# Another PSUM bank for the turned maxima at an attention's opening, and another order on VectorE

## What was changed

At the opening the maxima of the first two sequences are turned into the first of the two row-score banks instead of the bank `pv`. TensorE's wait for all four low halves moves from ahead of that turn to ahead of the next projection. Since the turned maxima now stand in a row-score bank, the next row scores wait until ScalarE has copied them out. VectorE takes the second maximum (and value chunks 12 or 14) ahead of the low halves K1 and Q1.

```diff
--- before.py
+++ after.py
@@ -620,15 +620,14 @@
                 else:
                     pe.wait_ge(qk_lo_out, proj_n(n, 2 * c + 2))
                 if opening:
-                    pe.wait_ge(qk_lo_out, proj_n(n, 4))
-                    turn_maxima(n, c, pv_bank)
+                    turn_maxima(n, c, score_bank[0])
                     for j in (v_chunks - 4, v_chunks - 3):
                         pe.wait_ge(*v_out_by(values, j))
                 score_keys(n, 2 * c)
+                if opening or late or closing:
+                    pe.wait_ge(rows_out, visit_n(n, c) + 1)
                 if opening:
                     score_rows(*after)
-                if opening or late or closing:
-                    pe.wait_ge(rows_out, visit_n(n, c) + 1)
                 shift(n, 2 * c)
                 if late:
                     score_rows(*after)
@@ -644,8 +643,10 @@
                 if after is not None:
                     score_rows(after[0], after[1] + 1)
 
-            def project_visit(kind, n, c):
-
+            def project_visit(kind, n, c, opening):
+
+                if opening:
+                    pe.wait_ge(qk_lo_out, proj_n(n, 4))
                 project_qk(kind, n + 1, 2 * c)
                 pe.wait_ge(exped, step_n(n, 2 * c) + 1)
                 project_qk(kind, n + 1, 2 * c + 1)
@@ -666,7 +667,7 @@
             def visit(kind, n, c, values=None):
 
                 score_visit(n, c, (n, 2) if c == 0 else (n + 1, 0), values)
-                project_visit(kind, n, c)
+                project_visit(kind, n, c, values is not None and c == 0)
                 turn_maxima(*((n, 1) if c == 0 else (n + 1, 0)),
                             pv_bank if values is not None and c == 0 else score_t_bank[0])
                 if values is None or c == 1:
@@ -935,7 +936,7 @@
                 else:
                     begin_cross(L)
                 n = pair_n(L, kind, 0)
-                maxima_out(n, 0, pv_bank)
+                maxima_out(n, 0, score_bank[0])
                 visit(n, 0, 0, True, True, False)
                 visit(n, 0, 1, True, True)
                 with act.Fori(1, pairs - 1) as i:
@@ -1113,10 +1114,11 @@
                 norm_low(L, "self", 1)
                 maxima(n, 0)
                 v_out(L, "self", range(8, 12))
+                maxima(n, 1)
+                v_out(L, "self", range(12, 14))
                 qk_low(n, K1, True)
                 qk_low(n, Q1, True)
-                maxima(n, 1)
-                v_out(L, "self", range(12, 16))
+                v_out(L, "self", range(14, 16))
 
             def begin_cross(L):
                 n = pair_n(L, "cross", 0)
@@ -1129,10 +1131,10 @@
                 v_out(L, "cross", range(10, 12))
                 maxima(n, 0)
                 v_out(L, "cross", range(12, 14))
+                maxima(n, 1)
+                v_out(L, "cross", range(14, 16))
                 qk_low(n, K1, True)
                 qk_low(n, Q1, True)
-                maxima(n, 1)
-                v_out(L, "cross", range(14, 16))
 
             def attention(L, kind):
                 if kind == "self":
```

## What the kernel has to compute

```python
h = _layernorm(x, g1, b1)
x = _attention(h, h, wq1, wk1, wv1, wo1, bo1) + x
h = _layernorm(x, g2, b2)
x = _attention(h, cond, wq2, wk2, wv2, wo2, bo2) + x
...
attn = jnp.einsum('bqhd,bkhd->bhqk', q, k) * scale
attn = jax.nn.softmax(attn, axis=-1)
out = jnp.einsum('bhqk,bkhd->bqhd', attn, v)
```

## The kernel as it stood

| | |
|---|---|
| time, median of 3 runs | 602.84 us |
| the profiled execution's own time | 603.22 us |
| its span | 601.4 us |
| PE busy | 581.4 us (97%) |
| DVE (VectorE) busy | 438.2 us (73%) |
| ACT (ScalarE) busy | 319.4 us (53%) |
| TensorE's granted clock, mean | 0.999 |
| one maxima reduce on DVE, mean | 1208 ns |
| one low half (`qk_low`) on DVE, mean | 691 ns |
| one value copy on DVE, median | 680 ns |

### One profiled run, no edit

One profiled execution on the slowest core, in us unless ns is written; L12 is line 12 of the kernel. 1 busy time (PEld: TensorE's weight loads), 2 busy tenths in 40 slices (PEclk: granted clock), 3 DMA queues, 4 the chain that ended last, 5 costly groups with the idle time before them and its releaser, 6 DMA issues.

```text
span 601.4 us, 17540 instructions
## 1 busy us (share of the span) xinstructions
PE 581.4 (97%) x6877; PEld 455.9 (76%) x6877; DVE 438.2 (73%) x666; ACT 319.4 (53%) x481; POOL 333.6 (55%) x405
## 2 busy tenths in 40 slices
PE   5989999999989999999998999999998999999997
PEld 3767777779767777779877777777886777777886
DVE  6767887855777888754876888788466788878473
ACT  2656656641656656641465665665255665565242
POOL 5346766783266775684122567777624566766430
PEclk9999999999999999999999999999999999999999
DMA  5002322230002311241000132223200131121201
GB/s 193 1 3 68 84 72 62 52 110 19 1 1 64 87 47 38 48 120 27 1 2 1 32 90 68 68 58 95 58 2 1 26 82 38 36 50 40 56 1 36
DMA packets 33397, 29.10 MB, mean 48 GB/s; under 512 B 6384, under 2 KB 29936, under 8 KB 33328
## 3 DMA queue, kind: packets, MB, share of 16 engines
q1 hardware_dynamic: 32064, 27.28, 17.0%
q10 hardware_dynamic: 1184, 0.41, 0.3%
q0 software_dynamic: 80, 0.39, 0.2%
HBM read 10.76 MB, written 0.52 MB: 19 GB/s over the span
## 4 chain that ended last, share of the span: by engine, by line
PE 91%; DVE 6%; ACT 1%; DMA 1%; issue 1%
PE pv L601 18%; PE score_t L559 15%; PE score L681 10%; PE score_t L475 9%; PE score L544 7%; PE proj L475 7%; PE score_t L587 5%; PE score_t L480 5%; PE score_t L577 5%; PE proj L480 3%; DVE neg_wide L1077 2%; PE score_t L568 1%; PE proj L810 1%; PE pv L810 1%; PE score L475 1%; PE score L490 1%
## 5 line engine op out<-in xcount | busy, mean ns | idle before, releaser
L412 POOL TENSOR_TENSOR key_sum<-probs_t 128x512 f32<-128x512 f32 x128 | 163.1, 1286 | 112.5 <-ACT probs_t L880 112.5
L1077 DVE TENSOR_REDUCE neg_wide<-score 128x4 fp32r<-128x1024 f32 x128 | 154.7, 1208 | 62.9 <-PE score L544 62.9
L880 ACT ACTIVATE probs_t<-score_t 128x1024 f32<-128x1024 f32 x128 | 125.7, 1024 | 45.6 <-PE score_t L577 45.6
L601 PE MATMUL pv<-probs_t,v_sb 128*32 128x256 f32 x2048 | 122.3, 379 | 0.0
L1085 DVE RECIPROCAL inv_rows<-score_t 128x256 f32<-128x256 f32 x56 | 97.9, 1748 | 17.3 <-PE score_t L587 17.3
L891 ACT ACTIVATE heads_t<-pv 128x512 f32 (+1 forms) x64 | 38.2, 597 | 134.5 <-PE pv L601 134.5
L422 POOL TENSOR_TENSOR heads_t<-heads_t,inv_wide 128x512 f32 (+1 forms) x64 | 82.2, 1284 | 25.3 <-ACT heads_t L891 11.4
L601 PEld LDWEIGHTS pv<-probs_t,v_sb 128*32 128x32 f32 x2048 | 64.9, 110 | 33.4
L559 PE MATMUL score_t<-q_hi,k_lo 64*128 64x256 f32 x512 | 74.4, 283 | 5.5 <-DVE k_lo L1068 5.5
L559 PE MATMUL score_t<-q_hi,k_hi 64*128 64x256 f32 x512 | 73.5, 279 | 0.0
L559 PE MATMUL score_t<-q_lo,k_hi 64*128 64x256 f32 x512 | 73.3, 278 | 0.0
(11 more groups left out here) (137 smaller groups left out, 930.4 us busy)
## 6 DMA issues: line engine op xcount, KB each, us to landing
inv_wide<-inv_rows SPq DMA_DIRECT2D x256, 64.0 KB, 2.0
wq_raw<-in_wq_dram SPq DMA_DIRECT2D x8, 256.0 KB, 3.5
wo_sb<-in_wo_dram SPq DMA_DIRECT2D x32, 64.0 KB, 2.1
wv_raw<-in_wv_self_dram SPq DMA_DIRECT2D x4, 256.0 KB, 4.3
wk_raw<-in_wk_self_dram SPq DMA_DIRECT2D x4, 256.0 KB, 4.8
w_up_raw<-in_w_up_dram SPq DMA_DIRECT2D x4, 256.0 KB, 2.9
wv_raw<-in_wv_cross_dram SPq DMA_DIRECT2D x4, 192.0 KB, 2.6
wk_raw<-in_wk_cross_dram SPq DMA_DIRECT2D x4, 192.0 KB, 2.8
```

The costliest lines, as they stand in the source:

```text
L412: pool.tensor_tensor(key_sum[:, b], p[:, :, 0, :], p[:, :, 1, :], ALU.add).then_inc(key_summed, 1)
L601: m = nc.tensor.matmul(pv_bank[32 * j:32 * (j + 1), r * seq:(r + 1) * seq], v_sb[:, b * seq_tiles + kt, at:at + 32], probs_t[:, b, hh, kt, :],
L880: nc.scalar.activation(probs_t[:, b].rearrange("p h k q -> p (h k q)"), score_t[:, (b % 2) * 1024:(b % 2 + 1) * 1024], ACT.Exp).then_inc(e ...
L1077: nc.vector.tensor_reduce(to, score[:].rearrange("p (h s k) -> p h s k", h=2, k=seq), AX.X, ALU.max, negate=True).then_inc(maxed, 1)
```

## Expected

TensorE, busy for 97% of the span, was taken as the bound. Two cross openings gaining 0.3 us each, 0.6 in all, against 0.35 us lost in two self openings, gave 0.3 us less: 602.5 us, range 601.6 to 603.3.

## Timing with the edit

Run time stayed within half a per cent, down by 0.14%.

The changed kernel takes 602.03 us (median of 22 runs, 601.48 to 602.45) against 602.85 us for the kernel before, run beside it (22 runs, 602.54 to 603.12): 0.82 us less. The ratio is 0.9986, 95% interval 0.9979 to 0.9992, so the gain is small but clear of the noise.

A forecast was written before the change was run, and what follows sets the result against it.

The forecast's parts named there:

- Of the four openings two wait, and they are the cross ones: Openings: TensorE's wait for the second maximum, found twice at 0.6 us each, was taken to lie in the two cross openings.
- The turn comes 0.75 us sooner and the third row scores 0.6 us sooner: Cross opening: turn near 164.95, 0.75 us sooner; ScalarE's last value chunk delays the maxima, third row scores near 166.15.
- VectorE's copy and two low halves hold the third maximum back: Cross opening: VectorE busy until about 166.9, third maximum ends near 168.1, fourth row scores start near 168.17, gaining 0.3 us.
- a start 0.05 us sooner than assumed: Cross opening: the second maximum was assumed to start at about 163.6, behind second row scores ending at 163.51.
- Each self opening loses 0.17 us: Self opening: row scores start near 30.83 instead of 30.66, passing on to the fourth; 0.35 us lost in two.
- the 0.14 us assumed: Self opening: about 0.14 us from an engine's end to a matmul, between the maxima out at 30.69 and row scores.

## Afterwards

### Why the prediction was right in direction and range, and half off in its sum

The forecast was 602.5 us, 0.3 us less than before, in a range of 601.6 to 603.3; measured were 602.03 us, 0.82 us less.

The main cause of the outcome: at the start of each of the two cross attentions (a cross opening) TensorE no longer waits 0.61 us for the second of the row maxima before it turns the maxima of the first two sequences. With VectorE's old order put back alone and the new bank kept, that wait of 0.61 us came back in full, twice, and the kernel took 603.5 us against 603.0 us of the kernel before beside it. With the new order alone and the old bank, the turn waited 1.57 us for the low halves of the queries and keys in a cross opening, and the kernel took 607.1 us. So the order frees the time, and the bank is what lets the order be changed.

Against this stands a loss that the bank brings: the next row scores now wait until ScalarE has copied the turned maxima out. It costs 0.2 us at the start of each of the two self attentions (a self opening).

Point by point:

- *Of the four openings two wait, and they are the cross ones.* Right: with the change in the cross openings alone the kernel took 601.88 us, 1.13 us below the kernel before beside it, and its self openings took 6.05 us as before.
- *The turn comes 0.75 us sooner and the third row scores 0.6 us sooner.* Nearly so: counted from the second row scores, the turn came 0.76 us sooner and the third row scores 0.70 us.
- *VectorE's copy and two low halves hold the third maximum back, so that only 0.3 us of a cross opening's gain reach the fourth row scores.* This is the step that failed. The second maximum and these three were laid end to end with their full durations, 1.21 + 0.68 + 2 x 0.69 = 3.27 us. In the trace of the changed kernel they took 3.02 us (163.12 to 166.14): from its start to that of the next instruction a copy or low half of 0.68 us takes 0.60 us, and the maximum of 1.23 us takes 1.14 us. With a start 0.05 us sooner than assumed, the last low half ended just as the third row scores did, and the third maximum, started 0.05 us behind the row scores, waited for these and not for VectorE. The gain was 0.61 us in each cross opening, twice the 0.3 us of the forecast.
- *Each self opening loses 0.17 us, since the next row scores wait for ScalarE.* The size is right, 0.20 and 0.19 us, but in part by luck, as two errors nearly cancelled: the row scores started only 0.09 us later, as 0.05 us passed from ScalarE's end to the matmul and not the 0.14 us assumed, and they took 0.50 instead of 0.40 us, because their weight load could not run ahead of the wait; the forecast had no such term. The cross openings pay it too: there the third row scores took 0.50 instead of 0.41 us. With the maxima copied out ahead of the last value chunk, both self openings were back at 6.06 us from the second to the fourth row scores (6.05 us before), a cross opening took 4.75 instead of 4.88 us, and the kernel took 601.51 us.

The sum with the measured terms is 2 x (-0.61) + 0.20 + 0.19 = -0.83 us, against -0.82 us measured.

The Trainium skill, page "VectorE: DVE Perf Modes", section "The DRAIN you can't avoid", says that the next instruction starts only when the pipeline has emptied, and that one which is not held starts earlier. Of this overlap on VectorE the trace shows 0.08 us, so it agrees with the second half: 0.60 us from start to start at 0.68 us of duration. For a sum over a queue, starts are to be read, not durations.

### What to carry to other kernels

An engine's queue is to be summed by the distance of starts in the trace, where instructions stand without idle time between them; summed durations made a wait here that did not exist, and it hid half of the gain. A wait on the bounding engine can be held by the order of another engine's queue, and a buffer may be what fixes that order: try both together, as neither alone gained anything here (607.1 us with the order alone, 603.5 us with the bank alone, 603.0 us before). A reused buffer moves a wait to whoever writes it next; look at what the engine that frees it does just before, as moving one copy of 0.60 us behind it brought back what the new bank had cost the self openings.

### What the runs showed of the hardware

A wait in front of a group of small matmuls cost more here than the time waited. In the changed kernel's first self opening the four matmuls of the third row scores took 0.50 us, their first weight load starting together with the first matmul; with the maxima copied out ahead of the last value chunk they took 0.40 us, the load 0.11 us ahead. The Trainium skill, page "TensorE: Matmul & The Clock Gate", section "Step-by-step: what each phase is for", says that TensorE pulls weight loads ahead of matmuls still running; the trace agrees, and shows that here a wait in front of the load and its matmul held both.

With VectorE's new order alone, the bank left as before, TensorE's granted clock fell to half (1.2 of 2.4 GHz) in the first cross opening after 1.57 us of idle time, and not in the second one after the same 1.57 us. From the second to the fourth row scores the first took 7.30 us and the second 6.45 us, so the slow stretch cost about 0.85 us up to there; the runs of this kernel spread from 605.84 us (mean granted clock 0.999) to 608.43 us (0.994).
